# Softmax attention: query and key products as row-half pairs, the row maximum as a 17th row of the queries

## Time and profile before

| | us |
|---|---|
| median of three runs | 358.57 |
| the profiled execution's own time | 357.3 |
| its span in the trace | 355.5 |
| TensorE (PE) busy | 295.0 (83%) |
| VectorE (DVE) busy | 212.1 (60%) |
| ScalarE (ACT) busy | 156.0 (44%) |
| mean granted TensorE clock | 0.899 of full |

### The profile page before, as it was taken

How to read it: one execution, slowest core, us unless ns; L and a number is a source line. 1 busy time by engine, 2 the same in 40 slices (tenths; PEclk the granted TensorE clock), 3 DMA queues, 4 the chain that set the end, 5 groups by cost and what they waited for, 6 DMA issues and landing times.

```text
span 355.5 us, 7002 instructions
## 1 busy us (share of the span) xinstructions
PE 295.0 (83%) x2814; PEld 166.8 (47%) x2814; DVE 212.1 (60%) x650; ACT 156.0 (44%) x254; POOL 62.4 (18%) x75
## 2 busy tenths in 40 slices
PE   0789988989788699999995929999999997558990
PEld 0357555768572333333333703455555555323660
DVE  0088978437858576767796591233647447674566
ACT  1023110235428503322322117988989886457520
POOL 8354460033426200000111000000101010100022
PEclk9999997599958899999997566999999999757997
DMA  8999200000000000000000030000000000000001
GB/s 233 350 224 220 58 2 2 2 2 6 2 1 0 2 0 0 2 0 2 1 0 2 0 46 22 2 3 2 2 2 2 2 0 3 0 1 2 0 13 34
DMA packets 10259, 11.04 MB, mean 31 GB/s; under 512 B 8098, under 2 KB 8357, under 8 KB 9971
## 3 DMA queue, kind: packets, MB, share of 16 engines
q1 hardware_dynamic: 9072, 8.06, 9.9%
q10 hardware_dynamic: 819, 2.38, 1.9%
q0 software_dynamic: 336, 0.16, 0.3%
HBM read 10.06 MB, written 0.69 MB: 30 GB/s over the span
## 4 chain that ended last, share of the span: by engine, by line
PE 56%; DVE 18%; ACT 13%; issue 6%; DMA 4%; POOL 1%; ACTq 1%; POOLq 0%; SPq 0%; DVEq 0%
PE ps L225 51%; ACT SP_ L469 7%; DMA xP<-in_patches_dram 2%; DVE up_sb L810 2%; POOL rstd L294 1%; ACT LQ_ L489 1%; PE ps L1392 1%; DVE Z L563 1%; DVE stat L547 1%; DMA qrows<-qp 1%; DVE up_sb L814 1%; ACT SP_ L408 1%; ACT mT L463 1%; DVE mv L553 1%; DVE yrec L716 1%
## 5 line engine op out<-in xcount | busy, mean ns | idle before, releaser
L469 ACT ACTIVATE SP_<-ps 128x1152 f32<-128x1152 f32 x64 | 68.7, 1130 | 18.5 <-PE ps L225 18.4
L225 PE MATMUL ps<-TA,w 64*128 64x384 f32 (+1 forms) x240 | 60.3, 598 | 6.7 <-ACT LQ_ L489 3.6
L294 POOL TENSOR_TENSOR rstd<-rstd,mhalf 96x4 f32<-96x4 f32 (+1 forms) x17 | 19.3, 1137 | 231.0 <-DVE rstd L558 231.0
L225 PE MATMUL ps<-RH,LQ_ 102*128 102x384 bf16 x192 | 40.3, 340 | 8.2 <-DMA LQ_<-qrows 6.7
L423 ACT ACTIVATE up_sb<-ps 128x384 f32<-128x384 f32 (+1 forms) x44 | 21.6, 490 | 49.0 <-PE ps L225 46.3
L225 PE MATMUL ps<-SP_,c 128*32 128x192 f32 x768 | 38.7, 335 | 1.5 <-DVE mT L877 0.6
L225 PEld LDWEIGHTS ps<-TA,w 64*128 64x128 f32 (+1 forms) x240 | 21.1, 207 | 26.1 <-issue 11.5
L225 PEld LDWEIGHTS ps<-SP_,c 128*32 128x32 f32 x768 | 22.9, 111 | 15.8 <-issue 10.9
L225 PEld LDWEIGHTS ps<-RH,LQ_ 102*128 102x128 bf16 x192 | 16.0, 100 | 27.8 <-ACT SP_ L469 11.0
L810 DVE TENSOR_TENSOR up_sb<-up_sb,ps 128x384 f32<-128x384 f32 (+1 forms) x33 | 18.1, 550 | 13.6 <-ACT up_sb L423 13.4
L225 PE MATMUL ps<-up_sb,c 128*64 128x192 f32 (+1 forms) x176 | 24.0, 352 | 1.9 <-DVE up_sb L814 1.9
(11 more groups left out here) (240 smaller groups left out, 466.8 us busy)
## 6 DMA issues: line engine op xcount, KB each, us to landing
LQ_<-in_rep_dram SPq DMA_DIRECT2D x8, 576.0 KB, 20.3
w<-in_w_dram ACTq DMA_DIRECT2D x1, 1345.5 KB, 10.4
c<-in_c_dram SPq DMA_DIRECT2D x1, 1177.0 KB, 14.6
xP<-in_patches_dram SPq DMA_DIRECT2D x3, 256.0 KB, 4.4
xP<-in_patches_dram ACTq DMA_DIRECT2D x3, 256.0 KB, 6.8
out_dram<-Y SPq DMA_DIRECT2D x8, 48.0 KB, 1.6
qrows<-qp SPq DMA_DIRECT2D x2, 144.0 KB, 4.0
LQ_<-qrows SPq DMA_DIRECT2D x16, 18.0 KB
```

The source lines that it names most:

```text
L225: return nc.tensor.matmul(out_, lhsT, rhs, start=start, stop=stop, **k)
L294: nc.gpsimd.tensor_tensor(part, part, mhalf[:, 0:tiles], ALU.pow).then_inc(S["rstd"], 1)
L469: nc.scalar.activation(TH[:, r % 4, :, :], ps[:, 3 * (r % 2):3 * (r % 2) + 3, 0:CW], ACT.Tanh).then_inc(S["tanh"], 1)
```

```diff
-QK = (5, 0)
+QK = ((5, 6), (7, 0), (1, 2), (5, 6), (7, 0), (1, 2), (0, 3), (1, 2))
+QK_FREE = (0, 0, 0, 1, 2, 3, 5, 6)
 # GpSimd
-                pool.wait_ge(S["rope_cs"], g + 1)
-                nc.gpsimd.tensor_tensor(TB[:, g * CW:(g + 1) * CW], kcs[:, g % 2, 0, :], kcs[:, g % 2, 1, :], ALU.add
+                cols = slice(g * CW, (g + 1) * CW)
+                pool.wait_ge(S["rope_cs"], 2 * g + 1)
+                nc.gpsimd.tensor_tensor(QA[:, cols], kcs[:, 2 * (g % 2), 0, :], kcs[:, 2 * (g % 2), 1, :], ALU.add
+                                        ).then_inc(S["queries"], 1)
+                pool.wait_ge(S["rope_cs"], 2 * g + 2)
+                nc.gpsimd.tensor_tensor(TB[:, cols], kcs[:, 2 * (g % 2) + 1, 0, :], kcs[:, 2 * (g % 2) + 1, 1, :], ALU.add
                                         ).then_inc(S["keys"], 1)
 # ScalarE
-                nc.scalar.copy(TB[0:D, g * CW:(g + 1) * CW], bank(XB[g], D, CW)).then_inc(S["xT"], 1)
+                nc.scalar.copy(TB[:, g * CW:(g + 1) * CW], bank(XB[g], 128, CW)).then_inc(S["xT"], 1)
-            for g in range(PAIRS):
-                act.wait_ge(S["mT_mm"], g + 1)
-                nc.scalar.copy(mT[:, 2 * g:2 * g + 2, :].rearrange("p b n -> p (b n)"), bank(4 + g, 128, CW)).then_inc(S["mT"], 1)
 # VectorE
-                scaled(XN, r2, g).then_inc(S["xn"], 1)
+                t = slice(4 * g, 4 * g + 4)
+                V_.tensor_tensor(XR[:, t, :, :], Z[:, t, :].unsqueeze(2).to_broadcast([P, 4, 2, D]),
+                                 r2[:, t].unsqueeze(2).unsqueeze(3).to_broadcast([P, 4, 2, D]), ALU.mult).then_inc(S["xn"], 1)
-            for g in range(PAIRS):
-                dve.wait_ge(S["qk_mm"], g + 1)
-                after(dve, "keys", g - 1)
-                for j, (dst, tab) in enumerate(((QA[:, g * CW:(g + 1) * CW], "qtab"), (kcs[:, g % 2, 0, :], "cos"),
-                                                (kcs[:, g % 2, 1, :], "sin"))):
+            def turned(n):
+                g, key = n // 2, n % 2
+                dve.wait_ge(S["qk_mm"], n + 1)
+                after(dve, "keys" if key else "queries", g - 1)
+                for j, tab in enumerate(("cos", "sin")):
+                    ...
+                    if key and j == 0:
+                        last = V_.scalar_tensor_tensor(dst, src, c("neg"), table, ALU.add, ALU.mult)
+                    else:
+                        last = V_.tensor_tensor(dst, src, table, ALU.mult)
                 last.then_inc(S["rope_cs"], 1)
+            for n in range(2 * PAIRS):
+                turned(n)
-                if b == 1:
-                    dve.wait_ge(S["rstd"], ROOT["z2"] + 1)
-                    V_.tensor_tensor(Z[:, :, :], Z[:, :, :], bc(rstd[:, :], D), ALU.mult).then_inc(S["z2"], 1)
+            for g in range(PAIRS):
+                cols = slice(g * CW, (g + 1) * CW)
+                dve.wait_ge(S["mT_mm"], g + 1)
+                V_.tensor_tensor(QA[:, cols], bank(4 + g, 128, CW), QA[:, cols], ALU.add).then_inc(S["mT"], 1)
+            dve.wait_ge(S["rstd"], ROOT["z2"] + 1)
+            V_.tensor_tensor(Z[:, :, :], Z[:, :, :], bc(rstd[:, :], D), ALU.mult).then_inc(S["z2"], 1)
 # TensorE
-                after(pe, "rope_cs", g - 1)
-                for j, name in enumerate(("q", "k", "ks")):
-                    last = mm(ps[:, QK[g % 2] + j, 0:CW], w(name), TB[:, g * CW:(g + 1) * CW])
-                last.then_inc(S["qk_mm"], 1)
+                for key, name in enumerate(("q", "k")):
+                    n = 2 * g + key
+                    after(pe, "rope_cs", QK_FREE[n])
+                    for k in range(2):
+                        rows = slice(64 * k, 64 * k + 64)
+                        last = mm(ps[:, QK[n][k], 0:CW], w(name)[rows], TB[rows, g * CW:(g + 1) * CW])
+                    last.then_inc(S["qk_mm"], 1)
 # in scores(b)
+                if b > 1:
+                    keep_busy(1, bk + 1)
 # before scores(0) and before scores(1)
-            pe.wait_ge(S["rope_cs"], PAIRS - 1)
+            pe.wait_ge(S["rope_cs"], 5)
-            pe.wait_ge(S["rope_cs"], PAIRS)
+            pe.wait_ge(S["rope_cs"], 2 * PAIRS)
 # in key_scores(b)
-                    pe.wait_ge(S["mT"], PAIRS)
-                for part in range(2):
-                    for k in range(2):
-                        for h in range(NH):
-                            ...
-                            if part == 0:
-                                mm(dst, TB[rows, b * N + k * P:b * N + (k + 1) * P], QA[rows, b * N + k * P:(b + 1) * N],
-                                   start=(k == 0), stop=False, skip_group_check=True)
-                            else:
-                                last = mm(dst, c("neg")[rows], mT[rows, b, k * P:N], start=False, skip_group_check=True)
+                pe.wait_ge(S["mT"], b // 2 + 1)
+                for k in range(2):
+                    for h in range(NH):
+                        rows = slice(32 * h, 32 * h + 32)
+                        last = mm(ps[0:P, h, 2 * k * P:(2 * k + 2 - k) * P], TB[rows, b * N + k * P:b * N + (k + 1) * P],
+                                  QA[rows, b * N + k * P:(b + 1) * N], start=(k == 0), skip_group_check=True)
 # in weigh(b)
+                if b < PAIRS:
+                    pe.wait_ge(S["mT"], b + 1)
```

More of the change, by code:

```diff
@@ L57 @@
 for _name, _n in (("Wa", D), ("Wb", D), ("Wu", D + 1), ("WrT", D), ("ln1", 1),
-                  ("q", 128), ("k", 128), ("ks", 128), ("v", NKV * HD),
+                  ("q", 128), ("k", 128), ("v", NKV * HD),
                   ("rw", NE), ("w13", HALL), ("e1", NE // 2 * FE), ("ln2", 1),
@@ L66 @@
 _at = 0
-for _name, _n in (("qtab", N), ("cos", N), ("sin", N), ("neg", P), ("rank", NE), ("wo", D),
+for _name, _n in (("cos", N), ("sin", N), ("neg", 1), ("rank", NE), ("wo", D),
                   ("w2", MT * D), ("was", RND * U), ("ba", 1), ("bh", 1), ("b1", NE), ("gamma", D), ("beta", D),
@@ L94, in early_fusion @@
             "z1", "zT_mm", "zT", "gv_mm", "v_sb", "zv_mm", "zv", "p_mm", "p_sb", "lo_mm", "hz1", "h1",
-            "xn", "z2", "xT_mm", "xT", "v_mm", "vall", "qk_mm", "rope_cs", "keys", "s_mm", "nmax", "mT_mm", "mT",
+            "xn", "z2", "xT_mm", "xT", "v_mm", "vall", "qk_mm", "rope_cs", "queries", "keys", "s_mm", "nmax", "mT_mm", "mT",
             "st_mm", "p_exp", "p_sel", "sq", "mx0", "y_mm", "y_rec", "y_sb", "pr_mm", "x2",
@@ L178, in early_fusion @@
         QA = up_sb[:, :, :, :].rearrange("p a b n -> p (a b n)")[:, 0:TOK]
-        kcs = SP_[:, :, :, :, :].rearrange("p a b c d -> p (a b c d)")[:, 0:4 * CW].rearrange("p (i j n) -> p i j n", i=2, j=2)
+        kcs = SP_[:, :, :, :, :].rearrange("p a b c d -> p (a b c d)")[:, 0:8 * CW].rearrange("p (i j n) -> p i j n", i=4, j=2)
         qp = sb("qp", [P, 2, B, 3, U], BF16)
@@ L628, in _ @@
             r0, w31 = W64["rw"][0], W64["w13"][0] + W64["w13"][1]
-            V_.tensor_scalar(w64[0:D, q0:v1], w64[0:D, q0:v1], w("ln1")[0:D], None, ALU.mult)
+            V_.tensor_scalar(w64[:, q0:v1], w64[:, q0:v1], w("ln1"), None, ALU.mult)
             V_.tensor_scalar(w64[:, r0:w31], w64[:, r0:w31], w("ln2"), None, ALU.mult).then_inc(S["lnw_ready"], 1)
@@ L669, in _ @@
             queries_input(3)
-            for g in range(PAIRS):
-                dve.wait_ge(S["qk_mm"], g + 1)
-                after(dve, "keys", g - 1)
-                for j, (dst, tab) in enumerate(((QA[:, g * CW:(g + 1) * CW], "qtab"), (kcs[:, g % 2, 0, :], "cos"),
-                                                (kcs[:, g % 2, 1, :], "sin"))):
-                    last = V_.tensor_tensor(dst.rearrange("p (i n) -> p i n", i=2),
-                                            ps[:, QK[g % 2] + j, 0:CW].rearrange("p (i n) -> p i n", i=2),
-                                            c(tab).unsqueeze(1).to_broadcast([128, 2, N]), ALU.mult)
+            def turned(n):
[3 more added lines that the diff above has]
+                for j, tab in enumerate(("cos", "sin")):
+                    dst = kcs[:, 2 * (g % 2) + key, j, :].rearrange("p (i n) -> p i n", i=2)
+                    src = ps[:, QK[n][j], 0:CW].rearrange("p (i n) -> p i n", i=2)
+                    table = c(tab).unsqueeze(1).to_broadcast([128, 2, N])
+                    if key and j == 0:
+                        last = V_.scalar_tensor_tensor(dst, src, c("neg"), table, ALU.add, ALU.mult)
+                    else:
+                        last = V_.tensor_tensor(dst, src, table, ALU.mult)
                 last.then_inc(S["rope_cs"], 1)
+            for n in range(2 * PAIRS):
+                turned(n)
             def head_columns(b, t):
-                return mx[:, b, t, :].rearrange("p (h o) -> p h o", h=NH)[:, :, 0]
+                return mx[:, b, t, :].rearrange("p (h o) -> p h o", h=NH)[:, :, HD]
             dve.wait_ge(S["mx0"], 1)
@@ L1140, in input_rows @@
                 for t in range(4):
-                    last = nc.tensor.transpose(bank(XB[g], D, 4, P)[:, t, :], XN[:, 4 * g + t, :], ident[0:P, 0:P])
```

(33 more changed lines are left out.)

## The result

The changed kernel takes 359.43 us (median of 20 runs, 356.78 to 372.36) against 358.06 us (median of 20, 353.39 to 361.17) before. The ratio is 1.0089, 95% interval 1.0056 to 1.0123: slower by a little under one per cent. Ratios here leave out executions more than 1.5% above the fastest of the same kernel; the profiled execution took 362.58 us with a span of 360.8 us and is one of these, so its stages are read against a second trace, that of a run with five filler products (whose results nobody reads) added where the loop begins and nothing else changed (356.86 us).

The account below looks back on a forecast made before the run. Bounds: TensorE in products, VectorE then TensorE's halved clock in scores, TensorE alone in the loop. Savings of 4.5 and 4.5 us make 9; an early clock drop, two chances in five, costs about 5: likeliest 351.5 us, range 347 to 356.5.

Parts of the forecast that it names:

- the rival: Products: VectorE's four table steps a pair instead of three, with wider input scalings, set the pace whatever the clock does.
- about 3 us near 45 us: Products: TensorE stands this long because pair 1's keys wait for a bank VectorE frees only after the last input scaling.
- two chances in five: Products: chance given that the new 3 us stand drops the TensorE clock early, costing about 5 us of the gain.
- The row it had read: Scores, kernel before: the clock fell after a stretch with 1.17 us of TensorE work in 2.
- about 5 of these: Products: us lost, out of the 9 us gain, if the stand drops the clock early.
- the nine that it is taken from: Whole kernel: 9 us saved if the clock holds, 4.5 up to the loop and 4.5 in it.
- The loop was to save 4.5 us: Image loop: period 2.77 to about 2.1 us in five images, about 0.4 us gained in each of the first three.
- The front end with a held clock was to gain 4.5 us: Products and scores: about 4 us from full clock, about 1.5 from adds and first key scores, together with 1 lost.
- the 5.5 of the forecast: Scores and transposes: about 4 us from full clock, about 1.5 from adds by pair and the first key scores.
- the table steps: Products: VectorE pays four 0.5 us steps instead of three, 8.2 us instead of 6.1; tables end 1 us later, near 54.1.
- the fillers in the scores: Scores: with the moved multiplication they close the TensorE gap; full clock for six images and transposes gives about 4 us.
- All told 9 us if the clock holds: Whole kernel: total saving without an early clock drop, 4.5 us in the loop and 4.5 us ahead of it.

## Why the prediction was wrong

The changed kernel was forecast at 351.5 us, with 347 to 356.5 as the range, and took 359.43 against 358.06 before; slower had been given 8 chances in 100. The main cause of the outcome is the clock of TensorE in the products. The new use of the PSUM banks makes TensorE stand (wait with nothing to do) 2.86 us before the keys of pair 1, the granted clock falls from 1.00 to 0.50 in that stand or within 1.2 us behind it, and the remaining products run at 1.2 GHz until 58 to 60 us.

With twelve filler products (whose results nobody reads) in that stand, five more where the loop over the images begins, and one GpSimd instruction moved, the same kernel takes 351.61 us, 2.0% under the kernel before (ratio 0.980, interval 0.970 to 0.990); with the five alone it takes 358.67. The time from the products just ahead of the change's first instruction to the exponential of image 0, the first of the loop, leaves out how the executions differ before and behind. It is 35.04 us in each of the three traces with the stand filled, 39.12 and 40.23 in the two with it open, and 38.10 in the kernel before. So the fall costs 4.1 to 5.2 us. VectorE's four table steps a pair, the rival, are the same in all five traces of the changed code.

A stand put into the kernel before, with no work added, brought the fall too, and made that kernel 365.78 us, 7.6 us more; 3.8 of these are the stand itself.

Point by point:

- The forecast found the stand from the diff ("about 3 us near 45 us", measured 2.86) and named the fall of the clock as its danger. It then gave the fall two chances in five. This is the step that failed. Its sum is 349.6 us with a held clock and 354.6 with a fall, and 351.5 is the mean of the two by these chances. The row it had read, a clock that fell behind a stretch with 1.17 us of work in 2, was of a milder gap than the one to come; in every trace where the stand was left open (the changed kernel, the same with the entry fillers alone, the kernel before with the stand, and the changed kernel with VectorE's table steps of pair 0's queries moved earlier, which left a stand of 1.96 us) the clock fell.
- With the fall, 354.6 us was left, and 359.43 was measured. The price of the fall, "about 5 of these", is right: 4.1 to 5.2 us. What was too large is the nine that it is taken from, by the next three points.
- The loop was to save 4.5 us and saved 3.3: from the first to the last exponential 18.56 us before, 15.30 after. The set of products that went was priced at 0.68 us, its start to the start of the projection; but the set that is now the last before a product on all rows took 0.68 from its start to that product's, where it had taken 0.49 before another set, so 0.19 of the 0.68 stayed. The period fell by 0.49 us, 2.77 to 2.28. One of the five periods that were to save 0.68 each ends behind the last exponential, and of its gain nothing reached the router.
- Behind the loop time was lost: from the last exponential to the router's it took 15.93 us before and 17.89 after. GpSimd's inverse root for the router stood ahead of the causal zeroing of image 6; with shorter periods the zeroing came 1.3 us late and TensorE stood 0.78. Then the clock fell ahead of the router's first transposes instead of behind them, and these and the first logits took 0.85 and 1.45 us instead of 0.50 and 0.94. Together that is most of the 2.0 us. The forecast had no term for this stretch. With the root one image later it took 16.44 and 16.19 us, in two kernels that also have the stand filled.
- The front end with a held clock was to gain 4.5 us and gained 3.1 (38.10 to 35.04). The scores and what follows them, up to the first exponential of the loop, gave 5.4 us, the 5.5 of the forecast: eight images took 12.3 us of VectorE's maxima in the run with all fillers instead of 15.1, and from the last maximum to the exponential it took 2.0 instead of 4.6. The term that missed is the table steps: the tables were to end 1 us late, and the first maximum came 2.35 us late, since VectorE also waits 1.30 us for the queries of pair 2, and the queries and keys of a pair took 1.70 us on TensorE, not 1.5.
- That the fillers in the scores closed the gap there is not shown. In the changed kernel the clock was 1.00 from 62 us to the loop, but so it was in the kernel before with a stand added, from 60 us on, and that kernel has no fillers there. No run took them out.
- "All told 9 us if the clock holds": with both places filled and the root moved it was 6.2 us (351.61 against 357.85 for the kernel before, run beside it): in the traces 3.1 from the front end and 3.3 from the loop, less 0.3 behind it. That this lies at the forecast's 351.5 us is chance: the forecast was for the kernel without the fillers.

The Trainium skill, "TensorE: Matmul & The Clock Gate", "What's actually happening", says that the throttled state is the default and that activity releases it, and that where the change falls is not tied to the kernel's own start. The traces agree in part. The clock fell in the stand and not in the same place filled with products; but with the table steps of pair 0's queries moved earlier it stayed at 0.50 through 26 us of the loop in which TensorE shows busy all the time, and there the measurement decides. That the place moves between executions is borne out by the two traces in which the stand was left open at 2.86 us: it fell 1.8 us after the stand's start in the changed kernel and 4.0 us after it in the one with fillers at the loop's entry.

What stays open: why the clock, once down in the loop, came back within 4 us in one execution and not for 44 us in another; no run was made for it. What the fillers in the products bring without the moved inverse root, with the clock held at the loop's entry, was not tried, nor was the value of the later inverse root by itself with a held clock.

## What to carry to other kernels

Before a change is priced by busy times, list the new waits of TensorE that it makes: where a bank's reader on another engine has other work queued ahead of it, the wait is as long as that work, and here 2.86 us of it cost 4.1 to 5.2 us behind it, in products at half clock. A wait that can't be removed can be filled with products that write a free bank, and each such place has to be filled: with the loop's entry left open, executions of 366 us remained. A set of small products is worth what it takes when another such set follows, 0.49 us here, and not the 0.68 up to the start of a product on all rows, as the set that is then last takes these 0.68 itself. And executions are best compared from a point just ahead of the change: here they lay up to 1.5 us apart before it did anything.

## What the runs showed of the hardware

- The clock fell in or just behind stands of 3.81 and 2.86 us and behind one of 1.96 us with one of 0.66 behind it. At the loop's entry, with stands of 1.25 and 0.34 us, it fell in two traces (twelve fillers in the products alone; the table steps of pair 0's queries moved earlier) and held in two (the changed kernel; twelve fillers and the later inverse root).
- A busy TensorE did not bring the clock back by itself: with the table steps of pair 0's queries moved earlier, the windows from 76 to 102 us show TensorE busy throughout with the clock at 0.50, and the loop took 25.54 us instead of 15.30. Most products of the loop are on 32 rows or of 32 output columns; whether that matters was not tried.
- Pairs of 64-row products on the two row halves run together: the four of queries and keys took 1.70 us from start to end (39.97 to 41.67 us), less than the three 128-row products they replace (2.18 us).
